# Layer norms by the batch statistics operation, their scaling shared by two engines; a node table scaled and stored in five parts

**Trace summary.** How to read it: one execution, slowest core, us unless ns; L and a number is a source line. 1 busy time by engine, 2 the same in 40 slices (tenths; PEclk the granted TensorE clock), 3 DMA queues, 4 the chain that set the end, 5 groups by cost and what they waited for, 6 DMA issues and landing times. The chain is left out here.

```text
span 8358.4 us, 152930 instructions
## 1 busy us (share of the span) xinstructions
PE 5760.2 (69%) x32873; PEld 4634.0 (55%) x33057; DVE 5311.7 (64%) x15276; ACT 3000.4 (36%) x7465; POOL 5337.3 (64%) x5324
## 2 busy tenths in 40 slices
PE   0004445535556966997997997998588878887886
PEld 0004435534445845776776776777366656665664
DVE  8003347664441237777777777777688868887888
ACT  0001100000011214444444444444466646655664
POOL 4777777757712136776776776776377657756774
PEclk9996677766678978999999999999799989999998
DMA  6001123323308953333343333433233333323332
GB/s 231 10 2 46 53 67 103 103 79 105 105 29 278 371 183 94 106 105 102 105 106 102 105 105 102 106 105 90 74 94 95 87 82 94 94 71 96 95 93 72
DMA packets 597887, 866.00 MB, mean 104 GB/s; under 512 B 273775, under 2 KB 412013, under 8 KB 596374
## 3 DMA queue, kind: packets, MB, share of 16 engines
q0 software_dynamic: 233280, 595.84, 25.5%
q1 hardware_dynamic: 364502, 269.16, 10.6%
HBM read 740.80 MB, written 125.75 MB: 104 GB/s over the span
## 5 line engine op out<-in xcount | busy, mean ns | idle before, releaser
L1760 POOL DMA_INDIRECT hs<-tab_agnn,rec x1952 | 1896.7, 972 | 649.5 <-issue 557.4
L2203 POOL DMA_INDIRECT hs<-tab_gat,rec x1464 | 1602.6, 1095 | 577.3 <-issue 432.3
L1826 DVE CUSTOM_DVE_ANT_0 prod<-psG,hs 128x256 f32<-128x256 f32 x1952 | 829.3, 480 | 408.8 <-DMA hs<-tab_agnn,rec 320.8
L1889 PE MATMUL psG<-HN,ohT 128*128 x3904 | 965.3, 391 | 14.8 <-DVE lg L1826 7.9
L2235 DVE TENSOR_REDUCE mt<-psL 128x2 f32<-128x1024 f32 x732 | 860.1, 1216 | 144.9 <-PE psL L2356 87.6
L1906 PE MATMUL psV<-hs,pr 128*128 128x258 f32 x3904 | 931.5, 382 | 0.0
L1843 ACT ACTIVATE prT<-cand,mn 128x512 f32<-128x512 f32 x488 | 352.3, 722 | 1166.6 <-DVE mn L1786 1159.6
L1889 PEld LDWEIGHTS psG<-HN,ohT 128*128 128x128 f32 x3904 | 710.0, 192 | 108.3 <-issue 19.7
L1906 PEld LDWEIGHTS psV<-hs,pr 128*128 128x128 f32 x3904 | 706.1, 191 | 80.1
L2372 PE MATMUL psV<-msg,oh 128*128 128x260 f32 x2928 | 732.7, 395 | 0.0
L805 PE MATMUL psT<-ident,oh 128*128 128x128 f32 x416 | 95.9, 373 | 857.5 <-DVE oh L770 857.5
(11 more groups left out here) (340 smaller groups left out, 12092.3 us busy)
## 6 DMA issues: line engine op xcount, KB each, us to landing
w<-in_L_gnn_w SPq DMA_DIRECT2D x224, 512.0 KB, 5.8
hs<-tab_agnn,rec POOLq DMA_INDIRECT x1952
fwd_d<-acc SPq DMA_DIRECT2D x10, 2730.0 KB, 34.1
fw<-fwd_d SPq DMA_DIRECT2D x104, 260.0 KB, 2.7
hs<-tab_gat,rec POOLq DMA_INDIRECT x1464
rec<-rec_d SPq DMA_DIRECT2D x1166, 10.0 KB, 1.8
b<-in_L_gnn_b SPq DMA_DIRECT2D x113, 128.0 KB, 6.4
x<-xbuf SPq DMA_DIRECT2D x112, 128.0 KB, 6.0
```

What stands on the lines that cost most here:

```text
L1760: nc.gpsimd.indirect_dma_start(out=hs[:, j, g, :], out_offset=None, in_=k.tab_agnn, in_offset=bass.IndirectOffsetOnAxis(ap=rec[:, j, g, 0: ...
L1826: ins = V.tensor_tensor_reduce(prod[:, h2, g, :], psG[:, bank(j2, half), m, :], hs[:, j2, g, 0:D], hs[:, j2, g, D:D + 1], 0.0, ALU.mult, A ...
L1889: mm = nc.tensor.matmul(psG[:, bank(j1, half), m, :], ohT[:, j1 % 2, 2 * half + m, :], pick(HN, b, slice(None)).rearrange("p a c -> p (a c ...
L2203: nc.gpsimd.indirect_dma_start(out=hs[:, j, g, :], out_offset=None, in_=k.tab_gat, in_offset=bass.IndirectOffsetOnAxis(ap=rec[:, j, g, 0:1 ...
```

**Timings so far.**

| | before |
|---|---|
| time, median of 3 runs | 8364.05 us (8363.69 to 8366.19) |
| the profiled execution's time | 8360.1 us |
| its span | 8358.4 us |
| PE busy | 5760.2 us (69%) |
| DVE busy | 5311.7 us (64%) |
| ACT busy | 3000.4 us (36%) |
| POOL busy | 5337.3 us (64%) |

**Task.**

```python
def _layernorm(x, axis=-1, eps=1e-05):
    m = jnp.mean(x, axis=axis, keepdims=True)
    v = jnp.var(x, axis=axis, keepdims=True)
    return (x - m) / jnp.sqrt(v + eps)

h = jnp.maximum(_layernorm(x), 0.0); x = x + L0(h, ...)   # weighted means over edges
h = jnp.maximum(_layernorm(x), 0.0); x = x + L1(h, ...)   # graph convolution, then experts
h = jnp.maximum(_layernorm(x), 0.0); x = x + L2(h, ...)   # attention by angle, 4 layers
h = jnp.maximum(_layernorm(x), 0.0); x = x + L3(h, ...)   # graph attention, 3 layers
# inside L1:
h = feats * jax.lax.rsqrt(deg_out)[:, None]               # the scaled table
m = jax.ops.segment_sum(h[src], dst, num_segments=n) * jax.lax.rsqrt(deg_in)[:, None]
```

**Modification.** Three things. The statistics of a norm come from one `bn_stats` per block of 128 x 256, which gives count, mean and count times variance of the even and of the odd columns; six small DVE operations join the halves. The scaled, shifted and rectified result is written without a scratch tile: of each part of five blocks ACT does three in one operation each, DVE two in two operations each, and the semaphore of the result counts twice as much. The table of the graph convolution is multiplied and stored in five parts. The waits on `ln_h` follow the new count.

```diff
@@ -513,7 +513,7 @@
                     sp.dma_start(table[NP:NP + P, :], zeros[:, 0:table.shape[1]]).then_inc(s_zeroed, 16)
                 sp.wait_ge(s_gbd, 112)
                 sp.wait_ge(s_zeroed, (-(-MT // NB) + FILLS + len(tables)) * 16)
-                sp.wait_ge(k.sems.ln_h, (norm.n + 1) * NORM_PARTS)
+                sp.wait_ge(k.sems.ln_h, (norm.n + 1) * (2 * NORM_PARTS))
                 sp.dma_start(rows(k.tab_bwd[0:NP, :]), k.H[:, :, DH:D]).then_inc(k.sems.ln_st, 16)
                 sp.wait_ge(k.sems.ln_st, 16)
 
@@ -550,53 +550,60 @@
 class Norm:
 
 
+    OPS = 8
+    BY_DVE = 2
+
     def __init__(self, nc, k, sb, to=None):
         self.nc, self.k = nc, k
         self.to = k.H if to is None else to
         self.n = k.norms
         k.norms += 1
-        self.sq = sb("sq", [P, NB, D], F32)
-        self.mean = sb("mean", [P, NB], F32)
+        self.stats = sb("stats", [P, NB, 6], F32)
+        self.shift = sb("shift", [P, NB], F32)
+        self.apart = sb("apart", [P, NB], F32)
         self.var = sb("var", [P, NB], F32)
         self.root = sb("root", [P, NB], F32)
         self.rstd = sb("rstd", [P, NB], F32)
 
     def on_vector(self, dve):
         nc, k, q, n = self.nc, self.k, self.k.sems, self.n
-        sq, mean, var, root, rstd = self.sq, self.mean, self.var, self.root, self.rstd
+        stats, shift, apart, var, root, rstd = self.stats, self.shift, self.apart, self.var, self.root, self.rstd
         V = nc.vector
-        for c in range(NORM_PARTS + 1):
-            if c < NORM_PARTS:
-                V.tensor_reduce(mean[:, norm_part(c)], k.X[:, norm_part(c), :], AX.X, ALU.add).then_inc(q.ln_sum, 1)
-            if c >= 1:
-                dve.wait_ge(q.ln_sum, n * NORM_PARTS + c)
-                V.tensor_scalar(mean[:, norm_part(c - 1)], mean[:, norm_part(c - 1)], -1.0 / D, None, ALU.mult).then_inc(q.ln_mean, 1)
-        for c in range(NORM_PARTS):
-            dve.wait_ge(q.ln_sq, n * NORM_PARTS + c + 1)
-            ins = V.tensor_reduce(var[:, norm_part(c)], sq[:, norm_part(c), :], AX.X, ALU.add)
-        c = Chain(dve, q.ln, n * 3)
+        c = Chain(dve, q.ln, n * self.OPS)
+        for b in range(NB):
+            ins = V.bn_stats(stats[:, b, :], k.X[:, b, :])
         c.done(ins)
+        c.mark(V.tensor_tensor(apart[:, :], stats[:, :, 1], stats[:, :, 4], ALU.subtract))
+        c.mark(V.tensor_tensor(var[:, :], stats[:, :, 2], stats[:, :, 5], ALU.add))
+        c.done(V.tensor_tensor(shift[:, :], stats[:, :, 1], stats[:, :, 4], ALU.add))
+        c.done(V.scalar_tensor_tensor(out=apart[:, :], in0=apart[:, :], scalar=D / 4.0, in1=apart[:, :], op0=ALU.mult, op1=ALU.mult))
+        c.done(V.tensor_tensor(var[:, :], var[:, :], apart[:, :], ALU.add))
         c.done(V.tensor_scalar(var[:, :], var[:, :], 1.0 / D, LN_EPS, ALU.mult, ALU.add))
         dve.wait_ge(q.ln_sd, n + 1)
-        c.done(V.reciprocal(rstd[:, :], root[:, :]))
-        for c in range(NORM_PARTS):
-            for b in range(NB)[norm_part(c)]:
-                ins = V.tensor_scalar(sq[:, b, :], k.X[:, b, :], mean[:, b:b + 1], rstd[:, b:b + 1], ALU.add, ALU.mult)
+        V.reciprocal(rstd[:, :], root[:, :]).then_inc(q.ln_sum, 1)
+        dve.wait_ge(q.ln_sum, n + 1)
+        c.done(V.scalar_tensor_tensor(out=shift[:, :], in0=shift[:, :], scalar=-0.5, in1=rstd[:, :], op0=ALU.mult, op1=ALU.mult))
+        for p in range(NORM_PARTS):
+            of = norm_part(p)
+            for b in range(of.stop - self.BY_DVE, of.stop):
+                ins = V.tensor_scalar(self.to[:, b, 0:D], k.X[:, b, :], rstd[:, b:b + 1], shift[:, b:b + 1], ALU.mult, ALU.add)
             ins.then_inc(q.ln_out, 1)
+            dve.wait_ge(q.ln_out, n * NORM_PARTS + p + 1)
+            for b in range(of.stop - self.BY_DVE, of.stop):
+                ins = V.tensor_scalar(self.to[:, b, 0:D], self.to[:, b, 0:D], 0.0, None, ALU.max)
+            ins.then_inc(q.ln_h, 1)
 
     def on_scalar(self, act):
         nc, k, q, n = self.nc, self.k, self.k.sems, self.n
-        sq, mean, var = self.sq, self.mean, self.var
-        for c in range(NORM_PARTS):
-            act.wait_ge(q.ln_mean, n * NORM_PARTS + c + 1)
-            for b in range(NB)[norm_part(c)]:
-                ins = nc.scalar.activation(sq[:, b, :], k.X[:, b, :], ACT.Square, bias=mean[:, b:b + 1])
-            ins.then_inc(q.ln_sq, 1)
-        act.wait_ge(q.ln, n * 3 + 2)
-        nc.scalar.activation(self.root[:, :], var[:, :], ACT.Sqrt).then_inc(q.ln_sd, 1)
-        for c in range(NORM_PARTS):
-            act.wait_ge(q.ln_out, n * NORM_PARTS + c + 1)
-            nc.scalar.activation(self.to[:, norm_part(c), 0:D], sq[:, norm_part(c), :], ACT.Relu).then_inc(q.ln_h, 1)
+        act.wait_ge(q.ln, n * self.OPS + 7)
+        nc.scalar.activation(self.root[:, :], self.var[:, :], ACT.Sqrt).then_inc(q.ln_sd, 1)
+        act.wait_ge(q.ln, n * self.OPS + 8)
+        for p in range(NORM_PARTS):
+            of = norm_part(p)
+            for b in range(of.start, of.stop - self.BY_DVE):
+                ins = nc.scalar.activation(self.to[:, b, 0:D], k.X[:, b, :], ACT.Relu, bias=self.shift[:, b:b + 1],
+                                           scale=self.rstd[:, b:b + 1])
+            ins.then_inc(q.ln_h, 1)
 
 
 def layernorm(nc, k, to=None):
@@ -1020,13 +1027,17 @@
                 dve.wait_ge(s_sd, 1)
                 nc.vector.reciprocal(rs[:, :, :], root[:, :, :]).then_inc(s_rs, 1)
                 dve.wait_ge(s_rs, 1)
-                nc.vector.tensor_tensor(k.acc[:, :, 0:D], k.H[:, :, 0:D], b3(rs[:, 1, :], D), ALU.mult).then_inc(s_rs, 1)
+                for n in range(NORM_PARTS):
+                    of = norm_part(n)
+                    nc.vector.tensor_tensor(k.acc[:, of, 0:D], k.H[:, of, 0:D], b3(rs[:, 1, of], D), ALU.mult).then_inc(s_rs, 1)
 
             @block.sync
             def _(sp):
-                sp.wait_ge(s_rs, 2)
-                sp.dma_start(rows(k.tab_gc[0:NP, :]), k.acc[:, :, 0:D]).then_inc(s_st, 16)
-                sp.wait_ge(s_st, 16)
+                for n in range(NORM_PARTS):
+                    of = norm_part(n)
+                    sp.wait_ge(s_rs, n + 2)
+                    sp.dma_start(rows(k.tab_gc[0:NP, :])[:, of, :], k.acc[:, of, 0:D]).then_inc(s_st, 16)
+                sp.wait_ge(s_st, 16 * NORM_PARTS)
 
         sum_messages(nc, k, 1, k.tab_gc, D)
 
@@ -2479,9 +2490,7 @@
         q.msg3 = sem("s_msg3")
         q.ln = sem("s_ln")
         q.ln_sum = sem("s_ln_sum")
-        q.ln_mean = sem("s_ln_mean")
         q.ln_out = sem("s_ln_out")
-        q.ln_sq = sem("s_ln_sq")
         q.ln_sd = sem("s_ln_sd")
         q.ln_h = sem("s_ln_h")
         q.ln_st = sem("s_ln_st")
```

**Predicted.** DVE was taken to bound each norm alone between barriers, the store the table. Norms 2, 3 and 4 gain 7.8 us each, 23.4 us, and the table 5.4, together 28.8: 8364 - 29 = 8335 us, between 8323 and 8351.

**After the run.** The kernel needs nearly the same time, 0.27% less.

| | before | after |
|---|---|---|
| time, median of 9 runs each | 8364.65 us (8354.13 to 8366.19) | 8341.82 us (8335.75 to 8348.54) |
| ratio, with its 95% interval | | 0.9973 (0.9963 to 0.9984) |
| the profiled execution's time | 8360.1 us | 8341.82 us |
| its span | 8358.4 us | 8340.1 us |
| DVE busy | 5311.7 us | 5279.2 us |

What follows compares the result with a forecast made beforehand.

Steps and rivals of the forecast that it cites:

- The statistics cost what a scaling of the same block costs: In a norm's statistics: 25 bn_stats at 0.33 us take 8.2 us in place of 14.5.
- The small operations: In a norm, from variance to scaling: joining the halves raises this step from 0.90 to about 1.9 us.
- The way to lose, several passes over the columns: In a norm's statistics: bn_stats makes more passes; at twice 0.33 us a block about 8360 us, at 0.9 us 8378.
- DVE ends the scaling: In a norm's scaling: DVE takes 6.5 us plus about 0.5 for waits, ACT's 15 blocks 6.0 us beside it.
- The store is the bound and starts after a fifth of the scaling: At the convolution's table: the 10.1 us store stays the bound, starts after 1.4 us instead of 6.82, gaining 5.4 us.
- Norm 1, beside POOL's scatter, changes nothing: At the first norm: no gain, as POOL's scatter of the records goes on over 400 us beside it and ends the block.
- Nothing else moves: Over the whole kernel: the gain summed only norms 2, 3 and 4, 23.4 us, and the table, 5.4 us.

Runs made afterwards that it cites:

- the table alone: The kernel before with only the table's scaling and store in five parts, norms in the old form: 8380.88 us against 8363.86, ratio 1.0019.

**Why the prediction was right, and what it left out.**

**The main cause.** The kernel is 22.8 us faster (8364.65 to 8341.82) because three layer norms that run alone between barriers take 7.2 us less each (25.0 to 17.8 us) and the scaling and store of the convolution's table 5.2 us less (18.0 to 12.9 us). That is 26.8 us. The rest is given back in loops that nobody edited: 4.0 us by these medians, 8.3 us by those of a second set of runs (8363.86 to 8345.32). Most of it, some 5 us, goes in the receive loop of the weighted means, because the new first norm has 11 more DVE instructions and moves that loop in DVE's instruction stream; POOL's 416 gathers in that loop then took 426.3 us instead of 419.5, as 77 of them and not 56 lasted over 1.1 us, most of these beside one DVE operation. Without any of the change, 11 idle instructions in the same place bring on such a delay, 3.9 us, and others: the kernel of before took 8386.91 us with them instead of 8359.87.

**The statistics cost what a scaling of the same block costs: right.** No row had this operation, and 0.33 us a block was taken from its nearest neighbour. It took 8.26 us for 25 blocks, 0.330 each, forecast 8.2. The small operations took 2.0 us, forecast 1.9. The way to lose, several passes over the columns, is out.

**DVE ends the scaling: wrong, the engine and the size.** The forecast had DVE at 7.0 us and ACT at 6.0. DVE needed 5.96 us (1777.74 to 1783.70), as its ReLU on two blocks took 0.49 us where two scalings took 0.74, and ACT needed 7.48, 0.499 us a block. I had priced ACT's operation by the square of the same block, 0.403 us, which reads a bias from SBUF and no scale. With ACT writing all 25 blocks and DVE idle it still took 0.496, so it is the operation's own price, the second operand's or the function's. The norm came to 17.8 us instead of 17.2, the gain to 7.2 instead of 7.8, or 1.9 us less for the three.

**The store is the bound and starts after a fifth of the scaling: right.** Forecast a gain of 5.4 us, measured 5.2; the DMA engines were filled for 10.4 us.

**Norm 1, beside POOL's scatter, changes nothing: the step that failed.** It is hidden behind the scatter, and that held: the scatter ended 0.2 us earlier. But what runs in hidden time still has a length in instructions. In the two traces of the whole change the weighted means ended 6.8 and 5.5 us later than before; with the first norm left old, 2.2 us later; with the whole change and 117 idle instructions on DVE, which make 128 with the norm's 11, 3.3 us earlier than in the kernel before. In the kernel before with 4 idle instructions further on, on SP or on DVE, and with the table alone, all with this loop unmoved, it was 0.6, 1.4 and 2.8 us later. The mean of the four traces with the loop moved by 11 is 5.6 us (the whole change twice, the norms without the table's change, and the kernel before with 11 idle instructions: 6.8, 5.5, 6.1 and 3.9), that of the six with it unmoved, the kernel before among them, 0.6: about 5 us are the place, with up to 4 us of spread among the unmoved.

**Nothing else moves: not true of the parts.** The forecast's sum adds up terms of single places, and the whole change came out within its range in part by luck, since the place of graph attention happened to be a cheap one: graph attention took 2461.8 and 2462.1 us, before 2461.2. The parts show how lucky that is. The new norms with the table's store left as it was gained 3 us instead of 21.6, with 2472.5 us in graph attention; the table's change with the old norms lost 17 us instead of gaining 5.2, with 2480.3 us there. Four idle DVE instructions in the kernel before, in place of the table's change, gave 2478.0 us and 21 us more in all; four on SP gave 2455.9 and no loss. The traces show where it goes: with the four on DVE, a small DVE operation of this loop was held until the end of a POOL gather 82 times of 366 instead of 3, and it and the multiplication behind it took 19.9 us more.

**What stays open.** The standing still of 0.11 to 0.12 us twice in a turn of 206 instructions is there in every trace of the receive loop; what brings it about is open. In both loops the loss shows as POOL and DVE meeting: longer gathers in the one, DVE's operation held to a gather's end in the other. Which pause moves which operation onto which gather was not taken apart. In graph attention a turn of 35.4 us grew to 35.8 with 4 more instructions. With the whole change but the old first norm, where this stretch grew by 7.4 us, next to nothing was held (6 of 366); there DVE stood idle 8.0 us longer ahead of one operation of the turn (28.2 us instead of 20.2), where one pause in each of the 54 turns would be some 6 us. Attention by angle took 3 us more in the whole change (2683.4 and 2683.0 us against 2680.2), but also with 4 idle instructions on SP (2683.5); with one trace of before, that is no finding. No padding that puts every loop of the whole change back to its old place was tried.

**What to carry to other kernels.**

Judge a change of a few tens of microseconds in a kernel of many loops stretch by stretch, not by its total: here each edited place gained the same in every kernel that had the edit unaltered, while totals ran from 23 us faster to 17 us slower. Before an edit is thrown out for a slower total, add a few idle instructions on the engine whose loops got longer, or take as many away; if the kernel before falls or rises in the same way, the edit's own work is not to blame. Then look in the longer loop for operations that last longer than others of their kind, and for what ran beside them. And price an operation by a row with the same operands and function, not only with the same shape: a ReLU with scale and bias took ACT 0.496 us where a square with a bias took 0.403, almost a quarter more.

**What the runs showed of the hardware.**

- In a loop of 206 DVE instructions that turned 15 times and more, DVE's instruction stream paused for 0.11 to 0.12 us at two places of each turn, 128 instructions apart. The pause moves by exactly as many instructions as are added ahead of it, and adding 128 leaves it in place. The Vector Engine (DVE) Microarchitecture Reference of the Trainium skill, section 1.2 "Instruction fetch and dispatch (NX sequencer)", has every instruction as 64 bytes wide; by that, as an estimate, 128 of them are 8 KB. The page of the profile has 88 transfers of kind "instruction" with 0.72 MB in all for the kernel before, 8.2 KB each, so the boundary may be that of blocks of code; but it has 17 more of 16 KB on another queue, and from 1200 to 1740 us, in which the loop paused some 30 times, only 5 such transfers ran in all. So the pauses are not each a transfer of code, and no run here shows their cause.
- The sum of such pauses is small (two a turn); the loops answered with up to 19 us in 2461. The price depends on where in the turn a pause falls, and not only on how many there are.
- DVE and POOL are slower beside each other. A DVE operation over 128 x 16 that takes 0.17 us took up to 0.415 us beside a POOL gather, and each of the 82 that took over 0.2 us in one kernel ended within 0.01 us of a gather's end. Of 416 gathers that mostly take 0.94 us, 56 took over 1.1 us (1.39 in the middle), and 53 of these met a DVE comparison over 128 x 512, which only 82 of the other 360 did.
- The batch statistics of a 128 x 256 block in f32 took 0.330 us, back to back, for mean and variance together, where a sum alone over five blocks took 1.475 us, 0.295 a block.
- A ReLU with no operand from SBUF beside the tile took DVE 0.49 us for two blocks where a scaling with two took 0.74.
